# A conditional-mix and LoRA feed-forward kernel: weight table in nine blocks over three row groups, MLP inputs in two loads on two queues

### Which function is being tuned?

```python
# x: 128 samples x 32 channels x 512; cond_128: 128 x 128
h = gelu(cond_128 @ W0 + b0)
h = gelu(h @ W1 + b1)
att = softmax(h @ W2 + b2)                     # one weight for each of K = 8 kernels
agg_w = einsum('bk,koi->boi', att, weight)     # a 32x32 mixing matrix for each sample
agg_b = att @ bias_k
m = einsum('boi,bih->boh', agg_w, x) + agg_b[:, :, None]
base = m @ W_base.T + b_base
w = sparsemax(m @ W_router.T + b_router)       # 8 experts, rank 16
return x + base + einsum('bser,bse,ero->bso', einsum('bsd,edr->bser', m, lora_A), w, lora_B)
```

### Which lines change?

The three unused places of wk and their columns are gone (512 columns become 384), and the nine blocks lie three to a row group in the order 0, 1, 2 / 4, 5, 6 / bias, 3, 7. The three products of the third row group are issued first, then the second half of first_tile(2), then the six others. The conditions' load is split: columns up to b0 (257 of 412) stay first on SyncE's queue, and the rest is issued on ScalarE's queue as ScalarE's first instruction, with a semaphore of its own.

```diff
--- before.py
+++ after.py
@@ -109,6 +109,7 @@
             return tile[:, at - n:at]
 
         embT, w0, b0, w1, w2, b2, b_router, b1, sign, is_lo = (columns(n, cond_sb) for n in (B, P, 1, P, K, K, E, 1, 1, 1))
+        FIRST = B + P + 1
         at = 0
         ident, inv_k = (columns(n, const_sb) for n in (P, E))
 
@@ -173,7 +174,7 @@
         ps_csum_small = ps_o_flat[:, 2 * 512 + BH:3 * 512 + BH].rearrange("p (h n) -> p h n", h=2)[:, :, 0:SMALL]
         ps_agg = ps_o_all[:, 4:6, :].rearrange("p c (g b) -> p (c g) b", b=B)
 
-        cond_in, wk_in = sem("cond_in"), sem("wk_in")
+        cond_in, mlp_in, wk_in = sem("cond_in"), sem("mlp_in"), sem("wk_in")
         b_row_in, const_in, lb_in = sem("b_row_in"), sem("const_in"), sem("lb_in")
         proj_in = [sem(f"proj_in{c}") for c in range(C)]
         x_in = [sem(f"x_in{t}") for t in range(TILES)]
@@ -181,7 +182,7 @@
         h0_mm, h0_done, h1_mm, h1_done, lg_mm = (sem(n) for n in ("h0_mm", "h0_done", "h1_mm", "h1_done", "lg_mm"))
         soft, exp_done, att_done = sem("soft"), sem("exp_done"), sem("att_done")
         att_mm, attT_done, abias_mm, abias_done = (sem(n) for n in ("att_mm", "attT_done", "abias_mm", "abias_done"))
-        agg_mm, mixm_zeroed, mixm_act, mixm_dve = (sem(n) for n in ("agg_mm", "mixm_zeroed", "mixm_act", "mixm_dve"))
+        agg_mm, agg_third_mm, mixm_zeroed, mixm_act, mixm_dve = (sem(n) for n in ("agg_mm", "agg_third_mm", "mixm_zeroed", "mixm_act", "mixm_dve"))
         agg_act, agg_dve = sem("agg_act"), sem("agg_dve")
         proj_hi_done = [sem(f"proj_hi_done{c}") for c in range(C)]
         csum_mm, wk_split = sem("csum_mm"), sem("wk_split")
@@ -225,7 +226,7 @@
             def load_proj(c):
                 sp.dma_start(proj_raw[:, c, :], proj[:, c * w:(c + 1) * w]).then_inc(proj_in[c], 16)
 
-            sp.dma_start(cond_sb[:, :], cond).then_inc(cond_in, 16)
+            sp.dma_start(cond_sb[:, 0:FIRST], cond[:, 0:FIRST]).then_inc(cond_in, 16)
             load_proj(0)
             sp.dma_start(wk_raw[:, :], wk).then_inc(wk_in, 16)
             load_proj(1)
@@ -305,7 +306,7 @@
             lo_proj(2)
             pool.wait_ge(abias_done, SPT)
             pool.wait_ge(csum_small_done, 1)
-            pool.wait_ge(cond_in, 16)
+            pool.wait_ge(mlp_in, 16)
             router_bias(slice(0, EARLY), 1)
             lo_proj(3)
             residual(0)
@@ -357,11 +358,14 @@
                                         ps_agg[CH * j:CH * j + CH].rearrange("p g (t s) -> p s t g", s=SPT)[:, s, tiles])
                 return cp
 
+
+            act.dma_start(cond_sb[:, FIRST:], cond[:, FIRST:]).then_inc(mlp_in, 16)
             act.wait_ge(warm_set, 1)
             nc.scalar.activation(warm[:, :], warm[:, :], ACT.Gelu).then_inc(warmed, 1)
             act.wait_ge(cond_in, 16)
             act.wait_ge(h0_mm, 1)
             nc.scalar.activation(h0[:, :], ps_h0, ACT.Gelu, bias=b0).then_inc(h0_done, 1)
+            act.wait_ge(mlp_in, 16)
             act.wait_ge(h1_mm, 1)
             nc.scalar.activation(h1[:, :], ps_h1, ACT.Gelu, bias=b1).then_inc(h1_done, 1)
             act.wait_ge(warmed, 1)
@@ -430,7 +434,7 @@
             nc.vector.tensor_copy(proj_hi[:, 0, :, :], raw(0)).then_inc(proj_hi_done[0], 1)
             lo_proj(0)
             dve.wait_ge(lg_mm, 1)
-            dve.wait_ge(cond_in, 16)
+            dve.wait_ge(mlp_in, 16)
             nc.vector.tensor_tensor(lg[:, :], ps_lg, b2, ALU.add).then_inc(soft, 1)
             dve.wait_ge(soft, 1)
             nc.vector.tensor_reduce(nmx[:, :], lg[:, :], AX_X, ALU.max, negate=True).then_inc(soft, 1)
@@ -585,6 +589,7 @@
             pe.wait_ge(cond_in, 16)
             nc.tensor.matmul(ps_h0, w0, embT, start=True, stop=True).then_inc(h0_mm, 1)
             keep_busy(3)
+            pe.wait_ge(mlp_in, 16)
             pe.wait_ge(h0_done, 1)
             nc.tensor.matmul(ps_h1, w1, h0[:, :], start=True, stop=True).then_inc(h1_mm, 1)
             first_tile(0, 0)
@@ -597,17 +602,22 @@
             pe.wait_ge(const_in, 16)
             nc.tensor.transpose(ps_attT, att[:, :, :, :].bitcast(F32).rearrange("p g n k -> p (g n k)"), ident).then_inc(att_mm, 1)
             first_tile(2, 0)
-            def aggregate(n, ps):
-                q, at = slice(n // 4 * CH, n // 4 * CH + CH), n % 4 * P
+
+            def aggregate(place, ps):
+                q, at = slice(place // 3 * CH, place // 3 * CH + CH), place % 3 * P
                 return nc.tensor.matmul(ps, wk_terms[q, at:at + P], attT[q, :], start=True, stop=True)
 
             pe.wait_ge(attT_done, 1)
             pe.wait_ge(wk_split, 2)
-            aggregate(NG, ps_abias).then_inc(abias_mm, 1)
-            for n in range(NG):
-                mm = aggregate(n, ps_agg[:, n, :])
+
+            aggregate(7, ps_agg[:, 3, :])
+            aggregate(8, ps_agg[:, 7, :]).then_inc(agg_third_mm, 1)
+            aggregate(6, ps_abias).then_inc(abias_mm, 1)
+            first_tile(2, 1)
+            pe.wait_ge(agg_third_mm, 1)
+            for place, n in enumerate((0, 1, 2, 4, 5, 6)):
+                mm = aggregate(place, ps_agg[:, n, :])
             mm.then_inc(agg_mm, 1)
-            first_tile(2, 1)
             for h in range(2):
                 first_tile(3, h)
             pe.wait_ge(ones_set, 1)
@@ -756,7 +766,7 @@
                            np.asarray(L0_cond_W1), np.asarray(L0_cond_W2), rows(L0_cond_b2), rows(L0_ffn_b_router),
                            np.asarray(L0_cond_b1)[:, None], sign, is_lo], axis=1)
     wk = np.concatenate([np.asarray(L0_cond_weight).reshape(K, -1)] + [np.asarray(L0_cond_bias_k)] * (128 // ch), axis=1)
-    wk = np.concatenate([wk, np.zeros((K, 3 * 128), wk.dtype)], axis=1)
+    wk = wk.reshape(K, 9, 128)[:, [0, 1, 2, 4, 5, 6, 8, 3, 7]]
     wk = np.repeat(wk.reshape(K, 3, -1).transpose(1, 0, 2)[:, None], 32 // K, axis=1).reshape(96, -1)
     b_row = np.asarray(L0_ffn_b_base)[None]
     lora_b = np.asarray(L0_ffn_lora_B).reshape(E * R, D)
```

### What did one profiled run look like?

How to read it: one execution, slowest core, us unless ns; L and a number is a source line. 1 busy time by engine, 2 the same in 40 slices (tenths; PEclk the granted TensorE clock), 3 DMA queues, 4 the chain that set the end, 5 groups by cost and what they waited for, 6 DMA issues and landing times.

```text
span 178.6 us, 3421 instructions
## 1 busy us (share of the span) xinstructions
PE 174.6 (98%) x1244; PEld 169.8 (95%) x1244; DVE 109.9 (62%) x387; ACT 84.1 (47%) x181; POOL 96.9 (54%) x85
## 2 busy tenths in 40 slices
PE   8999999999999999999999999999999999999993
PEld 5569999999999999999999999999999999999992
DVE  0785997675666555566655555665555566655583
ACT  4778366666454335534533454454345535433410
POOL 8279995435555444455544445555444455546460
PEclk9999999999999999999999999999999999999999
DMA  5992023344334224443433344343234534220205
GB/s 188 343 354 106 4 82 113 86 138 132 117 133 124 85 83 127 132 126 125 124 89 100 101 136 132 117 132 111 94 80 135 133 118 134 73 77 10 108 4 176
DMA packets 18704, 21.36 MB, mean 120 GB/s; under 512 B 8992, under 2 KB 9888, under 8 KB 18688
## 3 DMA queue, kind: packets, MB, share of 16 engines
q1 hardware_dynamic: 10624, 19.16, 32.7%
q10 hardware_dynamic: 8064, 1.99, 5.3%
HBM read 10.98 MB, written 8.39 MB: 108 GB/s over the span
## 4 chain that ended last, share of the span: by engine, by line
PE 96%; DVE 2%; DVEq 0%; issue 0%
PE ps_o L635 60%; PE ps_y L620 15%; PE ps_o L646 12%; PE ps_o L702 2%; PE ps_o L579 2%; PE ps_o L573 2%; PE ps_o L660 1%; PE ps_o L616 1%; PE ps_o L708 0%; DVE wk_terms L441 0%; PE ps_y L589 0%; DVE xs L560 0%; PE ps_o L641 0%; PE ps_y L586 0%; DVE wk_signed L439 0%; PE ps_o L602 0%
## 5 line engine op out<-in xcount | busy, mean ns | idle before, releaser
L271 POOL TENSOR_TENSOR xs<-xs,ab_row 128x512 f32<-128x512 f32 x32 | 41.5, 1296 | 66.1 <-ACT ab_row L330 66.0
L635 PE MATMUL ps_o<-proj_hi,y_hi 128*128 128x324 f32 x240 | 57.7, 322 | 0.0
L635 PE MATMUL ps_o<-proj_hi,y_lo 128*128 128x324 f32 x240 | 55.3, 311 | 0.0
L635 PE MATMUL ps_o<-proj_lo,y_hi 128*128 128x324 f32 x240 | 55.1, 311 | 0.0
L520 DVE TENSOR_TENSOR xs<-ps_o,xs 128x512 f32<-128x512 f32 x30 | 20.7, 691 | 46.1 <-PE ps_o L646 46.0
L274 POOL TENSOR_TENSOR xs<-xs,b_base 128x512 f32<-128x512 f32 x32 | 41.7, 1304 | 4.6
L635 PEld LDWEIGHTS ps_o<-proj_hi,y_lo 128*128 128x128 f32 x240 | 40.5, 188 | 0.0
L635 PEld LDWEIGHTS ps_o<-proj_lo,y_hi 128*128 128x128 f32 x240 | 40.3, 188 | 0.0
L330 ACT ACTIVATE ab_row<-csum,abias 128x512 f32<-128x512 f32 x32 | 23.2, 726 | 34.4 <-issue 34.3
L635 PEld LDWEIGHTS ps_o<-proj_hi,y_hi 128*128 128x128 f32 x240 | 38.4, 189 | 0.0
L321 ACT CAST y_hi<-ps_y 128x512 fp32r<-128x512 f32 x31 | 18.2, 587 | 42.1 <-PE ps_y L620 42.1
(11 more groups left out here) (99 smaller groups left out, 159.3 us busy)
## 6 DMA issues: line engine op xcount, KB each, us to landing
xs<-x_in_dram SPq DMA_DIRECT2D x32, 256.0 KB, 3.0
out_dram<-xs SPq DMA_DIRECT2D x30, 256.0 KB, 2.0
proj_raw<-proj_dram SPq DMA_DIRECT2D x4, 388.0 KB, 5.1
gT_parts<-g_parts ACTq DMA_TRANSPOSE x27, 2.3
lb_raw<-lora_b_dram SPq DMA_DIRECT2D x1, 256.0 KB, 6.5
b_base<-b_row_dram SPq DMA_DIRECT2D x1, 256.0 KB, 7.0
cond_sb<-cond_dram SPq DMA_DIRECT2D x1, 206.0 KB, 2.4
wk_raw<-wk_dram SPq DMA_DIRECT2D x1, 192.0 KB, 4.4
```

The lines of the kernel that those rows point to most:

```text
L271: nc.gpsimd.tensor_tensor(xs[:, t, :], xs[:, t, :], ab_row[:, t % 2, :], ALU.add).then_inc(x_ab_done, 1)
L635: mm = nc.tensor.matmul(ps_half(t, h), a[:, t % 2, c, :], b[:, c, h, :], start=(m < 2), stop=(m >= 6 * C - 2), skip_group_check=True)
```

### What were the times without the change?

| | before |
|---|---|
| time, median of 3 runs | 180.72 us |
| the profiled execution's own time | 180.53 us |
| its span in the trace | 178.6 us |
| TensorE busy (PE) | 174.6 us, 98% |
| VectorE busy (DVE) | 109.9 us, 62% |
| ScalarE busy (ACT) | 84.1 us, 47% |
| GpSimd busy (POOL) | 96.9 us, 54% |
| the chain that ended last | PE 96%, DVE 2% |
| of it, lines of the start on DVE | wk_terms L441 under 1%, wk_signed L439 under 1% |
| granted TensorE clock | full in all 40 slices |
| DMA moved in the second and third of 40 slices | 343 and 354 GB/s |
| loads | cond 206.0 KB landed 2.4 us after its issue, wk 192.0 KB, 4.4 us, proj four times 388.0 KB, 5.1 us |

### Faster or slower?

Run time stayed within half a per cent, up by 0.29%.

| | before | after |
|---|---|---|
| time, median of 13 runs each | 180.71 us | 181.22 us |
| ratio of after to before | | 1.0029, 95% interval 1.0020 to 1.0038 |
| the profiled execution's own time | 180.53 us | 181.43 us |
| its span in the trace | 178.6 us | 179.5 us |
| PE busy | 174.6 us | 175.5 us |

The kernel became slower by 0.51 us.

A forecast was written before the change was run, and what follows sets the result against it. The prediction took TensorE to bound the kernel; one gate of the first mix 0.1 us later, the other 0.15 to 0.2 us earlier, net 0.2 us gained to 0.1 us lost of 180.72 us: 180.6 us, range 180.2 to 181.0.

The forecast's parts named there:

- the sum for the moved passes: Before the loop: six last products stand behind first_tile(2)'s second half, 0.63 us, ending about 10.45 us; mixm copies end 0.1 us later.
- The rival named: First mix: later products push mixm's and bias copies, TensorE waits the whole 0.3 us, 181.0 us; chance of slower 0.12.
- The shorter table: Weight-table split before the softmax weights: two operations shrink by a quarter, 0.31 us together; products come about 0.3 us earlier.
- The two loads: Conditions' load at the start: a smaller first load pulls the MLP forward by no more than about 0.1 us.
- The gate of the column sums: Second column-sum product before the first mix, waiting for GpSimd and the table's last piece: 0.15 to 0.2 us earlier.
- the term that the prediction took as unchanged: TensorE's work: the change acts only in the first 13 us, and behind TensorE's earlier start the loop's work is the same.

### Why the prediction missed

The prediction was no measurable change, 180.6 us with 180.2 to 181.0; measured were 181.22 us against 180.71 before (ratio 1.0029, 1.0020 to 1.0038). Three pieces of work matter here: the nine small products on 32 partition rows, which give the mixing matrices and the bias; the passes of first_tile on all 128 rows, two to a call, with which TensorE fills its time; and the copies that lay the mixing matrices out as mixm, which the first mix of the loop needs.

**The main cause.** The second half of first_tile(2), full-array work of two passes, was moved in between the nine 32-row products. With that one call moved in the old kernel, and nothing else, the time rose from 180.49 to 181.25 us (ratio 1.0027, 1.0007 to 1.0048). It costs in two ways. First, a product parted from the others takes 0.25 us behind full-array passes, and the passes behind it take 0.20 us more: nine products took 0.85 us instead of 0.60 and six passes 2.03 instead of 1.83, 0.45 us together. With the bias product alone moved behind the passes, so that the copies were not late, the time from the first product to the loop's first projection grew by the same 0.45 us, and with this product done twice, parted by passes, by another 0.44 us. Of the 0.25 us a part is not the change of shape: the product of another row group had run beside the others at no cost of its own, and now stands alone. The traces do not part the two. Second, the last product ends late, so the copies to mixm, 2.2 to 2.3 us long, end when TensorE has no other work left: 0.29 us more, which the kernel with the bias product moved did not show.

The Trainium skill's page "TensorEngine Tiling (Array Packing)", section "Key Properties", says that changing the tiling mode, not just the tile, drains TensorE. The chains here agree with a cost on each side of the filler, 0.25 us at the products and 0.20 us at the passes behind them; they do not show what TensorE does in that time.

**The step that failed: the sum for the moved passes.** The prediction put 0.63 us for the two moved passes on the products' end alone and took TensorE's total work as the same, so that the loop would start between 0.2 us earlier and 0.1 us later. It read that price from passes that followed each other, 1.90 us for six, where only the first stands behind a 32-row product. In the changed kernel the nine products and six passes took 2.98 us instead of 2.43. The last product was forecast for 10.45 us and came at 11.29: 0.35 us of this is the later start of the products (9.51 us, forecast about 9.16), the rest their longer way. The rival named, 0.3 us lost by late copies for 181.0 us, had the right place of one of the two costs and lacked the other. That its size fits the 0.29 us is luck: it reckoned with ScalarE's copies 0.3 us later, and they started 1.14 us later, at 11.33 instead of 10.19 us, most of it under TensorE's own longer work.

**A cost not seen: the third group's products alone.** Before, one of the nine products used the third group of partition rows and started together with the first of the eight others. The new order puts three into the third group and issues them first, and the six others wait for them, since blocks of the third group now lie beside those of the first and the second in the same banks. With the nine products together but order and wait kept, they took 0.97 us instead of 0.60, and the loop's first projection came 0.37 us later after the first product; that kernel took 180.79 us (ratio 1.0007, 0.9989 to 1.0025). In the changed kernel the passes stand between, and the wait cost nothing to be seen: the six products started 0.06 us before the end of the two passes, as eight did (0.07 us) with only the passes moved. What is left is that three products run alone where one did, 0.47 instead of 0.25 us, less 0.12 us for six products behind the passes instead of eight: products and passes took 2.98 us, 0.10 us more than with the passes moved alone.

**The shorter table: right, but smaller.** Columns fell by a quarter, the two operations by 0.06 and 0.14 us, 0.20 together where 0.31 was forecast. A price in proportion to columns overstates what a shorter operation wins. That is the only gain found, and it shows only where TensorE waits for the weights: in two of the eight traces TensorE reached the transpose late, since a piece of the projection table landed at 7.09 and 7.63 us, and the shorter table, in one of the two, won nothing there.

**The two loads: nothing.** Forecast was up to 0.1 us. Alone in the old kernel they gave a ratio of 0.9994 (0.9978 to 1.0009), and taken out of the changed kernel they left it at 181.25 us. The first load, 128.5 KB instead of 206.0, landed 2.5 us after its issue instead of 2.4 us. The Trainium skill's page "DMA: Bandwidth & Descriptors", section "Issuing engines are not separate DMA queues", says that loads issued from several engines run on the same 16 DMA engines and interleave; the trace agrees as far as it goes: in each microsecond from 3 to 7 us the DMA engines were busy for a share of 0.93 to 1.03 with two queues and 0.95 to 1.08 with one.

**The gate of the column sums.** The prediction let the second column-sum product come 0.15 to 0.2 us earlier. In the changed kernel TensorE reached it late anyway, and it waited for nothing. Nor had it been a gate before: only the load of its weights had waited there, 0.25 us, while TensorE's own passes and products followed one another without a break from 8.98 to 13.95 us, the four passes of the column sums in the same 1.09 us as after. What set the first mix was TensorE's own work, the term that the prediction took as unchanged.

**The sum as measured:** 0.55 us for products and passes (0.45 for the passes in between, 0.10 for the third group's products alone), 0.29 us for the late mixm, less 0.20 us for the shorter table, is 0.64 us. The time rose by 0.51 us (0.36 to 0.69 by the interval). The difference is not resolved: the start of the products varied from 9.08 to 9.78 us between the eight traces.

### What carries over to other kernels?

A filler matmul between small ones is not free when it has another array shape: price it with the change of shape, once in and once out, from a row where such a change is seen, not from the middle of a run of equals. Products on different groups of partition rows ran side by side here, so what parts them costs that too. Before moving work in front of a product, ask what hangs on the last product of the group, here 2.3 us of copies, and whether TensorE has filler left to cover it afterwards. A sum read in one trace at the start of a kernel should be compared from a fixed event on, since the start itself moves by more than the change.

### What did the runs show of the hardware?

A change of array shape and back cost 0.45 us: two passes of 324 columns took 0.74 instead of 0.55 us behind a 32-row product, and a lone 32-row product took 0.25 us behind full-array passes. Products on different groups of 32 partition rows ran side by side: six on two groups took 0.56 us, three on one group 0.55 us.

The first tile's passes ran at two paces at the start, with the moment of change differing between executions. The timeline of the changed kernel, TensorE alone, shows the slower pace as late as 5.76 us:

```profile
5.22 0.75 PE L583 MATMUL ps_o<-proj_raw 128*128 128x324 f32 x1
5.76 0.73 PE L583 MATMUL ps_o<-proj_raw 128*128 128x324 f32 x1
```

With one load in the changed kernel, the same passes have the faster pace from 4.90 us on:

```profile
4.90 0.44 PE L580 MATMUL ps_o<-proj_raw 128*128 128x324 f32 x1
5.17 0.44 PE L580 MATMUL ps_o<-proj_raw 128*128 128x324 f32 x1
```

The two passes start 0.54 us apart in the first and 0.27 us apart in the second, a factor of two. The granted clock is 1.00, the 2.4 GHz level, in both stretches (busy times in windows of the changed kernel, 5 to 6 us: PE, PEld, DVE, ACT, POOL busy, then granted clock, DMA share, GB/s; with one load, 4.9 to 5.6 us, it is 1.00 as well):

```profile
5.00:6.00 1.00, 1.00 (x4) 0.61 (x4) 0.97 (x2) 0.46 (x2) 0.00 (x0) 1.00 1.03 356
```

The logits came at 6.65 us in the first and at 6.00 us in the second. This difference between executions is larger than the effect of the whole change. The cause of the two paces was not tested.
